# Float16 score operands and a new place for their low parts in the first attention

### What is the reference?

```python
q = decoded @ Wq.T + bq          # decoded: layer norm of x, (2, 2048, 512)
k = encoded @ Wk.T + bk          # encoded: the context, (2, 77, 512)
v = encoded @ Wv.T + bv
q = q.reshape(B, Sq, H, dh).transpose(0, 2, 1, 3)      # H = 16 heads, dh = 32
k = k.reshape(B, -1, H, dh).transpose(0, 2, 1, 3)
v = v.reshape(B, -1, H, dh).transpose(0, 2, 1, 3)
attn = softmax(einsum('bhqd,bhkd->bhqk', q, k))
z = einsum('bhqk,bhkd->bqhd', attn, v).reshape(B, Sq, D)
x = z + decoded
return (x - mean(x)) * rsqrt(var(x) + eps) * gamma + beta
```

### Which lines change?

Query and key parts become float16, and both are multiplied by 16 first; the exponential divides by 256 again. There are four buffers for the parts of the queries. ScalarE makes all four high parts of round 1 ahead, then in each unit the one for the same unit of the next round. GpSimd makes all four low parts of round 1 ahead, then two in unit 3 and two in unit 4 of a round, for the next round.

```diff
+Q_SCALE, K_SCALE = 16.0, 16.0
...
-        kbd_hi = sb("kbd_hi", [P, BATCH, KC, GROUP * CTX], f32r)
-        kbd_lo = sb("kbd_lo", [P, BATCH, KC, GROUP * CTX], f32r)
+        kbd_hi = sb("kbd_hi", [P, BATCH, KC, GROUP * CTX], f16)
+        kbd_lo = sb("kbd_lo", [P, BATCH, KC, GROUP * CTX], f16)
...
-        a_qs_hi = [sb(f"a_qs_hi{u}", [P, 4 * P], f32r) for u in range(2)]
-        a_qs_lo = [sb(f"a_qs_lo{u}", [P, 4 * P], f32r) for u in range(2)]
+        a_qs_hi = [sb(f"a_qs_hi{u}", [P, 4 * P], f16) for u in range(4)]
+        a_qs_lo = [sb(f"a_qs_lo{u}", [P, 4 * P], f16) for u in range(4)]
...
-                        last = product3(pe, psS[:, j, 0:ZC], a_qs_hi[q % 2][:, at], a_qs_lo[q % 2][:, at], kbd_hi[:, order[b], o, :], kbd_lo[:, order[b], o, :])
+                        last = product3(pe, psS[:, j, 0:ZC], a_qs_hi[q][:, at], a_qs_lo[q][:, at], kbd_hi[:, order[b], o, :], kbd_lo[:, order[b], o, :])
...
-                        nc.scalar.activation(at, psP[:, o, :].rearrange("p (q j) -> p q j", j=HEADS), ACT.Identity, bias=bq_col[:, o:o + 1]).then_inc(S["a_qT"], 1)
+                        nc.scalar.activation(at, psP[:, o, :].rearrange("p (q j) -> p q j", j=HEADS), ACT.Identity, bias=bq_scaled[:, o:o + 1], scale=Q_SCALE).then_inc(S["a_qT"], 1)
...
-                    last = nc.scalar.activation(a_p[q % 2][:], a_p[q % 2][:], ACT.Exp)
+                    last = nc.scalar.activation(a_p[q % 2][:], a_p[q % 2][:], ACT.Exp, scale=1.0 / (Q_SCALE * K_SCALE))
...
-                    query_high(b, 0, 0)
-                    query_high(b, 0, 1)
+                    for q in range(4):
+                        query_high(b, 0, q)
                     exps(b, 0, 0)
...
-                            if q < 2:
-                                query_high(b, o, q + 2)
-                            elif not final:
-                                query_high(b, o + 1, q - 2)
+                            if not final:
+                                query_high(b, o + 1, q)
...
+                steps.did(nc.vector.tensor_scalar(kT, kT, K_SCALE, None, ALU.mult))
...
-                    nc.gpsimd.tensor_tensor(a_qs_lo[q % 2][:], flat[:, bass.ds(o * SEQ + q * SEG, SEG)], a_qs_hi[q % 2][:].bitcast(f32), ALU.subtract).then_inc(S["a_qs_lo"], 1)
+                    nc.gpsimd.tensor_tensor(a_qs_lo[q][:], flat[:, bass.ds(o * SEQ + q * SEG, SEG)], a_qs_hi[q][:], ALU.subtract).then_inc(S["a_qs_lo"], 1)
...
-                    query_low(b, 0, 0)
-                    query_low(b, 0, 1)
+                    for q in range(4):
+                        query_low(b, 0, q)
...
                             if not first and q < 2:
                                 rstd(b, o - 1, (2 * q, 2 * q + 1))
-                            if q < 2:
-                                query_low(b, o, q + 2)
-                            elif not final:
-                                query_low(b, o + 1, q - 2)
+                            if q >= 2 and not final:
+                                query_low(b, o + 1, 2 * q - 4)
+                                query_low(b, o + 1, 2 * q - 3)
                             if not first and q < 2:
                                 output(b, o - 1, (2 * q, 2 * q + 1))
```

More of the change, by code:

```diff
@@ L128, in xattn_moe_tree @@
         qT = sb("qT", [P, KC, SEQ])
-        kbd_hi = sb("kbd_hi", [P, BATCH, KC, GROUP * CTX], f32r)
-        kbd_lo = sb("kbd_lo", [P, BATCH, KC, GROUP * CTX], f32r)
+        kbd_hi = sb("kbd_hi", [P, BATCH, KC, GROUP * CTX], f16)
+        kbd_lo = sb("kbd_lo", [P, BATCH, KC, GROUP * CTX], f16)
         v_all = sb("v_all", [P, BATCH, HEADS, VPAD])
         gamma_row, beta_row = sb("gamma_row", [P, DIM]), sb("beta_row", [P, DIM])
-        bq_col, bk_col = sb("bq_col", [P, KC]), sb("bk_col", [P, KC])
+        bq_col, bq_scaled, bk_col = sb("bq_col", [P, KC]), sb("bq_scaled", [P, KC]), sb("bk_col", [P, KC])
         a_norm = sb("a_norm", [P, HALF])
@@ L1086, in act_attention @@
                 act.wait_ge(S["pT_clear"], 1)
+                act.wait_ge(S["bq_scaled"], 1)
                 act.wait_ge(S["w_raw"], 16)
@@ L1101, in query_high @@
                     act.wait_ge(S["a_qT"], (b + 1) * HALF)
-                    nc.scalar.copy(a_qs_hi[q % 2][:], flat[:, bass.ds(o * SEQ + q * SEG, SEG)]).then_inc(S["a_qs_hi"], 1)
+                    nc.scalar.copy(a_qs_hi[q][:], flat[:, bass.ds(o * SEQ + q * SEG, SEG)]).then_inc(S["a_qs_hi"], 1)
                 def exps(b, o, q):
                     act.wait_ge(S["a_mx"], 4 * o + (b * HALF + q + 1))
-                    last = nc.scalar.activation(a_p[q % 2][:], a_p[q % 2][:], ACT.Exp)
+                    last = nc.scalar.activation(a_p[q % 2][:], a_p[q % 2][:], ACT.Exp, scale=1.0 / (Q_SCALE * K_SCALE))
                     last.then_inc(S["a_p"], 1)
@@ L1412, in dve_attention @@
                 for t in (kbd_hi, kbd_lo):
-                    steps.did(nc.vector.memset(t[:].bitcast(f32), 0.0))
+                    steps.did(nc.vector.memset(t[:], 0.0))
                 steps.did(nc.vector.memset(v_all[:], 0.0))
@@ L1418, in dve_attention @@
                 dve.wait_ge(S["const"], 16 * len(CONSTS))
+                nc.vector.tensor_scalar(bq_scaled[:], bq_col[:], Q_SCALE, None, ALU.mult).then_inc(S["bq_scaled"], 1)
                 dve.wait_ge(S["kv_made"], 1)
@@ L1424, in dve_attention @@
                 steps.settle()
+                steps.did(nc.vector.tensor_scalar(kT, kT, K_SCALE, None, ALU.mult))
                 for b in range(BATCH):
                     steps.did(nc.vector.tensor_tensor(v_is_number[b], v_f[b], v_f[b], ALU.is_equal))
+                steps.settle()
                 for part in (0, 1):
@@ L1435, in dve_attention @@
                             else:
-                                steps.did(nc.vector.tensor_tensor(kbd_lo[at], src, kbd_hi[at].bitcast(f32), ALU.subtract))
+                                steps.did(nc.vector.tensor_tensor(kbd_lo[at], src, kbd_hi[at], ALU.subtract))
                     steps.settle()
```

### What did one profiled run look like?

One profiled execution on the slowest core, in us unless ns is written; L12 is line 12 of the kernel. 1 busy time (PEld: TensorE's weight loads), 2 busy tenths in 40 slices (PEclk: granted clock), 3 DMA queues, 4 the chain that ended last, 5 costly groups with the idle time before them and its releaser, 6 DMA issues. The chain is left out here.

```text
span 2922.8 us, 37176 instructions
## 1 busy us (share of the span) xinstructions
PE 2541.8 (87%) x13866; PEld 1570.0 (54%) x13866; DVE 1381.8 (47%) x2470; ACT 938.9 (32%) x1366; POOL 664.6 (23%) x739
## 2 busy tenths in 40 slices
PE   4887778656886499999999999979868999999999
PEld 3787678545554356656656656655323444444444
DVE  5356446454776244444444444254574434444343
ACT  1333333333321333434434434143232222222222
POOL 0145215544433222222232222110230000000000
PEclk8888878766887699999999999989989999999999
DMA  4002000112201344443543443231340000000000
GB/s 151 0 15 72 29 15 0 58 46 71 87 30 58 142 119 100 137 118 98 158 100 105 142 106 98 79 116 62 126 173 1 29 30 20 10 29 30 29 15 15
DMA packets 75391, 206.02 MB, mean 70 GB/s; under 512 B 16283, under 2 KB 16667, under 8 KB 69146
## 3 DMA queue, kind: packets, MB, share of 16 engines
q1 hardware_dynamic: 55322, 168.87, 16.1%
q0 software_dynamic: 19968, 35.77, 6.2%
HBM read 152.07 MB, written 58.87 MB: 72 GB/s over the span
## 5 line engine op out<-in xcount | busy, mean ns | idle before, releaser
L368 PE MATMUL psP<-m_xT_hi,w_hi 128*128 128x320 f16 x1024 | 307.4, 300 | 1.6 <-DVE m_xT_lo L1755 1.6
L369 PE MATMUL psP<-m_xT_hi,w_lo 128*128 128x320 f16 x1024 | 307.4, 300 | 0.0
L370 PE MATMUL psP<-m_xT_lo,w_hi 128*128 128x320 f16 x1024 | 307.4, 300 | 0.0
L1378 ACT ACTIVATE e_act<-psP,bin_col 128x512 f32<-128x512 f32 x128 | 88.0, 687 | 503.1 <-DVE e_dec L2016 278.5
L368 PE MATMUL psS<-w_hi,m_hT_hi 128*128 128x512 f16 x640 | 242.9, 380 | 0.0
L370 PE MATMUL psS<-w_lo,m_hT_hi 128*128 128x512 f16 x640 | 242.9, 380 | 0.0
L369 PE MATMUL psS<-w_hi,m_hT_lo 128*128 128x512 f16 x640 | 242.9, 380 | 0.0
L1763 DVE SCALAR_TENSOR_TENSOR w_lo<-w_raw,w_hi 128x512 f16<-128x512 f32 x128 | 88.6, 692 | 264.7 <-ACT w_hi L1256 264.7
L368 PE MATMUL psP<-e_xT_hi,win_hi 128*128 128x512 f16 x512 | 196.3, 383 | 6.5 <-issue 6.3
L368 PE MATMUL psS<-wout_hi,e_mT_hi 128*128 128x512 f16 x512 | 195.1, 381 | 4.9 <-DVE e_mT_lo L2025 4.9
L1245 ACT ACTIVATE m_act<-psP 128x640 f32<-128x640 f32 x128 | 90.0, 703 | 340.2 <-PE psP L370 340.2
(11 more groups left out here) (388 smaller groups left out, 5249.0 us busy)
## 6 DMA issues: line engine op xcount, KB each, us to landing
w_raw<-in_L_ffn_moe_w_dram SPq DMA_DIRECT2D x32, 2048.0 KB, 8.1
d_X<-resid SPq DMA_DIRECT2D x16, 1024.0 KB, 5.6
X<-in_x_dram SPq DMA_DIRECT2D x8, 1024.0 KB, 12.2
ln2rows<-b_l SPq DMA_DIRECT2D x32, 256.0 KB, 2.0
resid<-X SPq DMA_DIRECT2D x32, 256.0 KB, 2.8
x<-d_X SPq DMA_DIRECT2D x32, 256.0 KB, 2.0
e_x<-x SPq DMA_DIRECT2D x8, 1024.0 KB, 5.3
out_dram<-e_x SPq DMA_DIRECT2D x8, 1024.0 KB, 4.2
```

The lines of the kernel that those rows point to most:

```text
L368: pe.matmul(out, lhs_hi, rhs_hi, start=first, stop=False)
L369: pe.matmul(out, lhs_lo, rhs_hi, start=False, stop=False)
L370: return pe.matmul(out, lhs_hi, rhs_lo, start=False, stop=last)
L1378: nc.scalar.activation(e_act[c % 2][:], bankU(c), ACT.Silu, bias=bin_col[:, c:c + 1], scale=UNSCALE).then_inc(S["e_act"], 1)
```

### How fast was the old version?

| | |
|---|---|
| median time | 2922.48 us (2919.21 to 2924.15) |
| the profiled execution's own time | 2924.78 us |
| its span | 2922.8 us |
| TensorE matmuls busy | 2541.8 us, 87% |
| VectorE, ScalarE, GpSimd busy | 1381.8, 938.9, 664.6 us |
| from 215.5 to 236.2 us: TensorE, VectorE, ScalarE, GpSimd busy | 17.27, 11.24, 7.23, 18.80 us |
| granted TensorE clock in that stretch | 0.83 of full speed |

### Faster or slower?

Faster: a run takes 0.74% less time than it did.

| | before | after |
|---|---|---|
| median, beside each other | 2923.45 us (5 runs) | 2901.98 us (2891.82 to 2910.92, 5 runs) |
| ratio | | 0.9926, 95% interval 0.9904 to 0.9948 |
| the same kernel, a second set of runs | 2925.1 us (14 runs) | 2907.22 us (5 runs), ratio 0.995, 0.9935 to 0.9966 |
| span of the profiled execution | 2922.8 us | 2902.1 us |
| TensorE waits for a low part | 37.9 us, 28 times | 24.6 us, 6 times |

The kernel became faster by 18 to 21 us. Source lines shift: the score matmuls are now L369 to L371, the low part is L2085, the output L2100 and L2104, the transposes L657, the values L666.

The account below looks back on a forecast made before the run. TensorE, working in order, was taken to wait for GpSimd's low parts. Each batch element gains 18 us less 2, two gain 32; float16 adds 2, setup costs 1, seams 4: 29 us off, 2893.5 us, range 2879 to 2910.

Parts of the forecast that it names:

- units that lose the clock: Units of a batch element still at TensorE's low clock: 2 us taken off the 18 us gained per element.
- The wait that comes back: Rounds 2 and 3: TensorE saves waits at three units, collects most again at the fourth; 2 us off a round.
- Round 1 has no outputs yet ... there about 2 us fall away at each of seven units: Rounds 1 and 4, free of GpSimd outputs or a next round: about 2 us a unit, 14 us per batch element.
- Round 4: Last round of a batch element, with no next round to prepare: about 2 us fall away at each unit.
- Float16 matmuls, 2 us: TensorE's matmuls with float16 parts: they may give 2 us over the whole kernel.
- Setup, 1 us more: Ahead of the first queries: scaling the keys costs about 1 us.
- Seams, 4 us lost: At the seams, where DMA and the last outputs set the pace: 4 us of the gain lost again.

### Why was the prediction right in its direction and range, and too high in its gain?

The forecast was 2893.5 us, a gain of 29 us, with a range of 2879 to 2910 us; the kernel took 2901.98 us, a gain of 21 us, and 2907.22 us in a second set, 18 us below the kernel before beside it.

**The main cause of the gain** is the new order: the low parts of the queries are ready when TensorE comes to the scores. TensorE's waits for them fell from 37.9 us in 28 to 24.6 us in 6. With the order and the four buffers alone, in float32r, the kernel took 2902.41 us (0.9925 of before); with float16 alone, in the old order, it took 2921.24 us (0.9997 of before, 0.9979 to 1.0014). So the order brought all that could be measured, and float16 nothing that stands clear of the scatter. This had been forecast, with 2 us for float16. The waits alone don't make up the whole gain: from the first unit to the last of both elements the time fell by 18.2 us, of which 12.1 us were idle time of TensorE and 6.1 us its busy time (9.3 and 11.7 us in the second profiles), as in most stretches behind the first round it ran more of the time at the high clock.

The rounds, by the starts of VectorE's maxima, one to a unit, in us; what was forecast for float16, setup, seams and units that lose the clock stands apart:

| | forecast gain | element 1, before and after | element 2, before and after | waits for a low part before, element 1 |
|---|---|---|---|---|
| round 1, units 2 to 5 | 8 | 33.9, 32.6 | 33.2, 35.7 | 0.8 |
| round 2, units 6 to 9 | 2 | 41.0, 37.6 | 48.9, 46.7 | 5.5 |
| round 3, units 10 to 13 | 2 | 41.2, 37.9 | 41.1, 38.6 | 5.7 |
| round 4, units 14 to 16 | 6 | 29.4, 25.3 | 29.3, 25.6 | 3.3 |

**The wait that comes back.** The forecast said that in rounds 2 and 3 TensorE would save its waits at three units and collect most of them at the fourth, because the first low part of the next round still stands behind both outputs of GpSimd. That is what the trace shows: one wait of 4.88 us, ended by the low part at 191.79 us, right behind the output. It is shown by the run in which that one low part goes ahead of the second output: 2884.15 us, 23 us below the change, with rounds of 31.3 us in the first batch element in place of 37.8. The term was too small: 2 us to a round forecast, 3.4, 3.3, 2.3 and 2.5 us measured. In round 2 of the first element only 0.7 us of that is waiting saved; the rest is busy time of TensorE, at a granted clock of 0.86 in place of 0.83. The chain from the first output to the scores got 1.5 us shorter, from 20.5 to 19.0 us.

**The step that failed: "Round 1 has no outputs yet ... there about 2 us fall away at each of seven units".** Four of those units lie in round 1, 16 us in both elements, less a part of the 4 us allowed for units that still lose the clock. Measured were 1.4 us gained in the first element and 2.5 us lost in the second. Two things were wrong in it.

First, the waits weren't there. Because round 1 has no outputs, GpSimd wasn't late in the kernel before either: behind the first scores, whose wait stayed (3.38 and 3.27 us), TensorE had waited 0.49 us at one unit and 0.33 us at the next, and not at all at the two ahead of them. The 2 us were taken from a later round, where the waits of the kernel before were 2.23, 0.64 and 2.41 us. In a second profile of the change, whose first element had none of the slow units told next, these four units gained 3.9 us and not 8.

Second, TensorE's clock took back what was gained: the change has units of 10.5 us with no wait in them, one in the first element and two in the second, in which the granted clock stood at 0.50 though the engine had been busy without a gap, by the profile: in the first element since 129.68 us, in the second since 368.57 us. The forecast took the low clock for a consequence of the wait ahead of a unit, from one unit of 10.0 us that followed 2.23 us of idling, and reckoned that it would go with the wait. That held in part: the kernel before had its clock at 0.50 from 146 to 148 us and from 156 to 158 us, right behind waits of 0.49 and 0.33 us, and the kernel after has neither spell. But it has another, between 138 and 146 us, where before had kept the high clock until 145 us.

Part of this may come with float16: in the old order the slow units stand there four times in four with float16 and not once in eight with float32r, and with float16 alone the stretches from the first to the sixth unit of the two elements together took 4.3 us longer than before (45.3 and 55.0 against 43.9 and 52.1 us). But float32r in the new order had a slow unit as well, of 10.8 us, once in four. Why the clock falls there, and whether float16 makes it fall, was not isolated and stays open.

On this the Trainium skill, page "TensorE: Matmul & The Clock Gate", sections "HAM oscillation — how this bites in real kernels" and "A second HAM failure mode: psum-queue depth-cycling", describes kernels that swing between the two levels because of idle stretches, long ones or many short ones. The trace agrees for the spell that begins within the 4.88 us of waiting (a granted clock of 0.95 from 188 to 190 us and of 0.50 from 190 to 196 us), and not for the spell near 139 us, which no idle time led up to for over 8 us; there the measurement decides.

**Round 4.** The forecast had 2 us at each of three units, 6 us an element; measured were 4.1 and 3.7 us. The waits of the three, 3.3 us before, are gone. The gain isn't even: one unit fell from 10.4 to 6.5 us, and the last rose from 9.0 to 9.6 us. The mechanism held, and the size was about two thirds.

**Float16 matmuls, 2 us.** At the full clock scores follow each other every 0.132 us instead of 0.142 (nine from 171.87 to 173.06 us; before, six from 226.63 to 227.48 us), and at the low clock every 0.256 us in both. That is 0.12 us a unit of twelve matmuls, 4 us over 32 units at the most, which the whole time doesn't show: the new order took 2902.41 us with float32r and 2901.98 and 2907.22 us with float16. The Trainium skill, the same page, section "Wait — 56ns, not 53.3ns?", has back-to-back matmuls at the number of columns over 2.4 GHz and about 2.5 ns more, and at the number over 1.2 GHz when cold; for 308 columns, an estimate of 131 and 257 ns. The trace agrees with both for float16, and for float32r at the low clock alone.

**Setup, 1 us more.** Scaling added 0.5 us to VectorE's chain from the bias of the keys to the first statistics (15.55 against 15.02 us). The first maximum came 2.8 us later in the first profile and 2.3 us in the second. Scaling isn't the cause of most of it, as in the new order with float32r and no scaling the first maximum came 3.0 us later as well; what is, stays open.

**Seams, 4 us lost.** Nothing was lost there: 107.0 us between the elements became 105.7 us, and what lies behind the last maximum was 2394.2 and became 2390.3 us, within the 2386.6 to 2394.2 us that the profiles have there.

So errors offset in part, and the total came nearer than its terms. In the profiled executions, 20.7 us apart, round 1 gave 1.1 us less than nothing where 16 were forecast, and round 4 of both elements 7.9 us instead of 12, and the start cost 2.8 us instead of 1; against that stood the 4 us allowed for the clock, 11.5 us instead of 8 from rounds 2 and 3, and 5.3 us gained at the seams instead of 4 lost. Of these 5.3 us, 4.0 lie in work that the change doesn't touch; that part was luck.

### What carries over to other kernels?

Where an engine works through its list in order, moving work early helps only up to the next long job that stays ahead of it: look at what the one item that is wanted first stands behind, and put that item ahead. Here four low parts were moved, and one of them in the wrong place held back as much again as the others had brought. Price what is saved in a stage by the waits of that stage: here a saving of 2 us a unit, read where GpSimd was late, was carried over to a round where it had been late by 0.5 us at the most. A unit that ran at the low clock behind a wait doesn't prove that the wait cost the clock; look for a spell without a wait ahead of it before the clock is added to the gain. And when two changes come together, run each alone: the one that made room can be without worth by itself.

### What did the runs show of the hardware?

- TensorE's granted clock fell from 1.00 to 0.50 near 139 us of the change's profile, in matmuls of 34 columns behind transposes, while the profile shows no gap of the engine since 129.68 us. Idle time right ahead wasn't needed for it here; gaps too short for the profile, which models the ends of matmuls, aren't ruled out.
- The same kernel had such a spell in the first element in one profile and not in the other, and in the second element in both. The kernels with float16 spread more from run to run: the change over 19 us in 5 runs (2891.82 to 2910.92) and 13 us in 5 more, float16 in the old order over 24 us in 10, the change with the one low part moved over 21 us in 4; before spread over 6 us in 5 runs, 10 in 14 and 13 in 11, the new order in float32r over 7 us in 6.
- GpSimd's subtraction of 128x512 took 1.15 us with a float16 high part and result, against 1.26 us in float32, so float16 makes it a little faster, not slower.
- A weight load of 128x128 in the scores took 0.10 us in float16 against 0.19 us in float32r at the full clock, and yet the matmuls behind them came only 0.010 us closer together.
